# GpSimd clips the second result of a binary convolution block, and ScalarE rounds before it adds the final bias

### Which function is being tuned?

```python
def bconv3x3(x, w, stride=1):
    bx = binarize(x)
    bw = binarize(w)
    return jax.lax.conv_general_dilated(bx, bw, window_strides=(stride, stride), padding=[(1, 1), (1, 1)], dimension_numbers=('NCHW', 'OIHW', 'NCHW'))
...
x_act, x_idle = (x[:, :P], x[:, P:])
residual = x_act
out = bn(bconv3x3(x_act, w1, stride=1), bn1_gamma, bn1_beta, bn1_mean, bn1_var)
out = hardtanh(out + residual)
x_idle = x_idle + move0_bias[None, :, None, None]
out = channel_shuffle(jnp.concatenate([out, x_idle], axis=1))
x_act2, x_idle2 = (out[:, :P], out[:, P:])
residual = x_act2
out = bn(bconv3x3(x_act2, w2, stride=1), bn2_gamma, bn2_beta, bn2_mean, bn2_var)
out = hardtanh(out + residual)
x_idle2 = x_idle2 + move1_bias[None, :, None, None]
out = channel_shuffle(jnp.concatenate([out, x_idle2], axis=1))
```

### Which lines change?

GpSimd gets the clips of the second result for the first 30 images, in two halves: the lower one after `sum_low`, the upper one after `sum_up` and after VectorE has packed the signs of a later image. VectorE has these clips no more and sums the lower half before the upper. ScalarE rounds the second convolution of image c - 2 ahead of the final bias of image c - 3. The last two images keep their clips on VectorE.

```diff
--- before.py
+++ after.py
@@ -176,6 +176,8 @@
         low_summed = [sem(f"low_summed{k}") for k in (1, 2)]
         up_summed = [sem(f"up_summed{k}") for k in (1, 2)]
         clipped = [sem(f"clipped{k}") for k in (1, 2)]
+        clipped_low = sem("clipped_low")
+        clipped_half = sem("clipped_half")
         moved = sem("moved")
         lower_signs = sem("lower_signs")
         pass_added = sem("pass_added")
@@ -308,12 +310,12 @@
                 nc.vector.scalar_tensor_tensor(out=x_up, in0=bank_view(buffers(k, n)[0]), scalar=gain[:, k:k + 1], in1=x_up,
                                                op0=ALU.mult, op1=ALU.add).then_inc(up_summed[k], 1)
 
-            def clip(k, part, *sums):
+            def clip(k, part, *sums, signal=None):
                 for summed, n in sums:
 
                     dve.wait_ge(summed[k], n + 1)
                 nc.vector.tensor_scalar(part, part, high[:, k:k + 1], low[:, k:k + 1],
-                                        ALU.min, ALU.max).then_inc(clipped[k], 1)
+                                        ALU.min, ALU.max).then_inc(signal or clipped[k], 1)
 
 
             for k in (0, 1):
@@ -383,20 +385,14 @@
                     pack(1, before, reused=last is not None)
                 if last is not None:
                     tile = main[main_slot(it, c - 3)[0]]
+                    sum_low(1, tile, last)
                     if in_halves(last):
-
-                        sum_low(1, tile, last)
-                        clip(1, rows(tile, HROWS, HROWS), (low_summed, last))
-                        sum_up(1, tile, last)
-                        clip(1, rows(tile, 0, HROWS), (up_summed, last))
-                        continue
-
+                        clip(1, rows(tile, HROWS, HROWS), (low_summed, last), signal=clipped_half)
                     sum_up(1, tile, last)
-                    sum_low(1, tile, last)
+                    if in_halves(last):
+                        clip(1, rows(tile, 0, HROWS), (up_summed, last), signal=clipped_half)
                 if ahead is not None:
                     scale_lower(ahead)
-                if last is not None:
-                    clip(1, tile[:, :], (low_summed, last), (up_summed, last))
                 if ahead is not None:
                     pack(0, ahead)
                 if now is not None:
@@ -523,6 +519,8 @@
                     act_engine.wait_ge(pass_in[slot], turn * 16 + 16)
                     nc.scalar.activation(pass_tile[slot][:, :], pass_tile[slot][:, :], ACT.Identity,
                                          bias=pass_add).then_inc(pass_added, 1)
+                if before is not None and not is_last(before):
+                    round_low(1, before, reused=last is not None)
                 if last is not None:
                     tile = main[main_slot(it, c - 3)[0]]
                     parts = (rows(tile, HROWS, HROWS), rows(tile, 0, HROWS)) if in_halves(last) else (tile[:, :],)
@@ -530,14 +528,16 @@
                         if part == 1 and is_last(before):
 
                             round_low(1, before, reused=True)
-                        act_engine.wait_ge(clipped[1], ended(last, part))
+                        if in_halves(last):
+                            act_engine.wait_ge(clipped_half, ended(last, part) - (IMAGES - 2))
+                        else:
+                            act_engine.wait_ge(clipped_low, last + 1)
+                            act_engine.wait_ge(clipped[1], last + 1)
                         nc.scalar.activation(done, done, ACT.Identity,
                                              bias=clip_bias[:, 1:2]).then_inc(out_final, 1)
                         if in_halves(last):
                             act_engine.wait_ge(out_final, ended(last, part))
                             store_out(last, main_slot(it, c - 3)[0], (1 - part) * HROWS, HROWS)
-                if before is not None and not is_last(before):
-                    round_low(1, before, reused=last is not None)
                 if leaving is not None:
                     act_engine.wait_ge(pass_added, leaving + 1)
                     store_pass(leaving, pass_slot(it, c - 1)[0])
@@ -559,6 +559,21 @@
                 half = lanes[:, a * HALF:(a + 1) * HALF]
                 nc.gpsimd.affine_select(out=half, in_=half, compare_op=ALU.not_equal, fill=1.0,
                                         base=-a, pattern=[[-2, HALF]], channel_multiplier=1).then_inc(s_lanes, 1)
+
+            def clip_half(part, summed, n):
+                pool.wait_ge(summed[1], n + 1)
+                return nc.gpsimd.tensor_scalar(part, part, high[:, 1:2], low[:, 1:2], ALU.min, ALU.max)
+
+
+
+
+            pool.wait_ge(s_params, 1)
+            for n in range(IMAGES - 2):
+                tile = main[n % MAIN_SLOTS]
+                clip_half(rows(tile, HROWS, HROWS), low_summed, n).then_inc(clipped_low, 1)
+                if n + 4 < IMAGES:
+                    pool.wait_ge(packed_ready[0], n + 5)
+                clip_half(rows(tile, 0, HROWS), up_summed, n).then_inc(clipped[1], 1)
 
 
 def kernel(x, L0_conv_w1, L0_conv_w2, L0_conv_bn1_gamma, L0_conv_bn1_beta, L0_conv_bn1_mean, L0_conv_bn1_var,
```

### What does the profiler show before the change?

One profiled execution on the slowest core, in us unless ns is written; L12 is line 12 of the kernel. 1 busy time (PEld: TensorE's weight loads), 2 busy tenths in 40 slices (PEclk: granted clock), 3 DMA queues, 4 the chain that ended last, 5 costly groups with the idle time before them and its releaser, 6 DMA issues. The chain is left out here.

```text
span 534.9 us, 6874 instructions
## 1 busy us (share of the span) xinstructions
PE 453.1 (85%) x2560; PEld 250.3 (47%) x2560; DVE 493.9 (92%) x388; ACT 425.7 (80%) x228; POOL 1.3 (0%) x9
## 2 busy tenths in 40 slices
PE   0677998888888998888889988888899888888691
PEld 0333555444544554455445555445555544554340
DVE  5257899999999999999999999999999999999984
ACT  2356798888898888888988888889988888887644
POOL 0000000000000000000000000000000000000000
PEclk9977999999999999999999999999999999999897
DMA  8939989999999999999999999999999999988875
GB/s 293 432 125 337 345 313 431 356 392 425 422 427 419 421 423 406 424 431 418 429 424 419 418 422 414 427 428 424 426 426 415 424 431 429 416 313 329 289 302 223
DMA packets 24279, 206.79 MB, mean 387 GB/s; under 512 B 3280, under 2 KB 3280, under 8 KB 12240
## 3 DMA queue, kind: packets, MB, share of 16 engines
q1 hardware_dynamic: 12208, 103.95, 49.0%
q10 hardware_dynamic: 12064, 102.77, 45.6%
HBM read 103.95 MB, written 102.76 MB: 386 GB/s over the span
## 5 line engine op out<-in xcount | busy, mean ns | idle before, releaser
L417 PE MATMUL conv<-packed,signs 128*128 128x392 f16 x2304 | 419.8, 339 | 65.1 <-DVE main L308 43.9
L417 PEld LDWEIGHTS conv<-packed,signs 128*128 128x128 f16 x2304 | 225.8, 99 | 248.4 <-issue 84.9
L534 ACT ACTIVATE main<-main,t 128x3136 f32<-128x3136 f32 (+1 forms) x34 | 93.7, 2755 | 59.3 <-DVE main L315 59.3
L315 DVE TENSOR_SCALAR main<-main,t 128x3136 f32<-128x3136 f32 (+1 forms) x66 | 122.6, 1858 | 0.3
L308 DVE SCALAR_TENSOR_TENSOR main<-conv,t,main 128x1568 f32<-128x1568 f32 x64 | 118.1, 1845 | 4.6 <-PE conv L427 4.6
L300 DVE SCALAR_TENSOR_TENSOR main<-low_conv,t,main 128x1568 f32<-128x1568 f16 x64 | 117.9, 1843 | 2.4 <-ACT low_conv L474 2.4
L474 ACT ACTIVATE low_conv<-conv 128x1568 f16<-128x1568 f32 x64 | 93.9, 1467 | 22.1 <-PE conv L417 18.1
L515 ACT ACTIVATE high<-main,t 128x3136 f32<-128x3136 f32 x32 | 92.7, 2896 | 9.8 <-DVE main L315 9.8
L293 DVE TENSOR_TENSOR packed<-upper,lower 128x1680 f16<-128x1680 f16 x64 | 66.0, 1031 | 17.0 <-PE conv L417 14.0
L484 ACT ACTIVATE upper<-main,t 128x1624 f16<-128x1624 f32 x32 | 52.7, 1648 | 11.7 <-DMA main<-x 9.7
L427 PE MATMUL conv<-low_conv,unpack 128*128 128x392 f16 x256 | 52.8, 328 | 6.3 <-ACT low_conv L474 6.3
(11 more groups left out here) (34 smaller groups left out, 5.8 us busy)
## 6 DMA issues: line engine op xcount, KB each, us to landing
main<-x SPq DMA_DIRECT2D x32, 1568.0 KB, 12.4
out<-main ACTq DMA_DIRECT2D x30, 1568.0 KB, 12.7
pass<-x SPq DMA_DIRECT2D x32, 784.0 KB, 15.6
main<-x SPq DMA_DIRECT2D x32, 784.0 KB, 8.0
out<-high ACTq DMA_DIRECT2D x32, 784.0 KB, 9.7
out<-pass ACTq DMA_DIRECT2D x32, 784.0 KB, 8.3
out<-main ACTq DMA_DIRECT2D x4, 784.0 KB, 3.3
main<-w SPq DMA_DIRECT2D x2, 576.0 KB, 6.9
```

Source lines behind the costliest of these rows:

```text
L315: nc.vector.tensor_scalar(part, part, high[:, k:k + 1], low[:, k:k + 1], ALU.min, ALU.max).then_inc(clipped[k], 1)
L417: ins = nc.tensor.matmul(conv[b][:, chunk * BANK:chunk * BANK + CHUNK], signs[k][:, tap * P:(tap + 1) * P], window[:, :, 0:SIDE], start=(t ...
L534: nc.scalar.activation(done, done, ACT.Identity, bias=clip_bias[:, 1:2]).then_inc(out_final, 1)
```

### What were the times without the change?

| what | value |
|---|---|
| time, median of 3 | 537.24 us (533.65 to 537.52) |
| profiled execution: time, span | 536.71 us, 534.9 us |
| TensorE (PE) busy | 453.1 us, 85% |
| VectorE (DVE) busy | 493.9 us, 92% |
| ScalarE (ACT) busy | 425.7 us, 80% |
| GpSimd (POOL) busy | 1.3 us |
| ScalarE's final bias (L534): busy, idle before it | 93.7 us, 59.3 us, ended by VectorE's clip (L315) |
| TensorE's taps (L417): idle before them, ended by `sum_up` (L308) | 43.9 us |
| mixed load, 784 KB: median from issue to landing | 8.0 us |
| HBM read, written | 103.95 MB, 102.76 MB, 386 GB/s over the span |

### Faster or slower?

The kernel now needs 13.4% more time.

The changed kernel takes 610.12 us (603.35 to 612.87, 4 runs) beside 536.46 us for the kernel before. The ratio is 1.1337 with a 95% interval of 1.1267 to 1.1407; it leaves out the run of 612.87 us, which counts as slow, being over 1.5% above the fastest. The change costs about 73 us. The profiled execution took 603.35 us with a span of 601.6 us.

The account below looks back on a forecast made before the run. The prediction took a ring over ScalarE and TensorE of 16.2 us an image, beside 15.20 us before, as the bound; its 1.0 us plus 0.2 us for the later PSUM buffer make 36 us over about 30 images: 572 us, 562 to 584.

Parts of the forecast that it names:

- the term for the order of the sums: Lower half summed first on VectorE: TensorE gets its second PSUM buffer about 1.8 us later; 0.2 us an image allowed.
- the path through the mixed load: The later PSUM buffer's delay passes through the mixed load of 8.0 us, part hidden as the DMA load eases.
- ScalarE's ring: Second rounding, bias, signs, copy, first rounding, TensorE's take-off, last 20 products, next second rounding: 16.2 us, adding 1.0 us an image.
- GpSimd's part: GpSimd's clips start long before ScalarE needs them and cost nothing unless a half takes over 4 us.

### Why was the prediction right in its direction and wrong in its size?

The loss comes from the two changes of order and not from GpSimd. The main cause, and the one that the prediction took for nearly nothing: VectorE's second upper sum, which hands a PSUM buffer back to TensorE, was moved behind the lower sum, and this makes a ring over VectorE and TensorE longer than VectorE's work was. That exchange alone, in the kernel before, took it from 534.42 to 588.15 us. ScalarE's rounding ahead of the final bias on top of it gave 609.64 us, and the full change with GpSimd's clips took 610.12 us. So of the 75 us of both changes of order the exchange brings 54 us when it comes first and ScalarE's order another 21 us, and GpSimd's clip adds nothing that can be measured. The split depends on what is there already. Among kernels with GpSimd's clip, ScalarE's order added 35 us with the old order of the sums (556.46 to 591.70 us) and the exchange added 34 us with ScalarE's old order (556.46 to 590.08 us). ScalarE's new order alone in the kernel before was not tried, so it is not shown which of the two alone costs more.

**The step that failed is the term for the order of the sums.** The prediction saw that TensorE gets its second PSUM buffer about 1.8 us later and allowed 0.2 us an image for it, as a delay that passes through the mixed load. It was mis-sized: the exchange alone costs 53.7 us, or 1.8 us an image over about 30. On top of ScalarE's new order, where the prediction put it, it cost 18 us in kernels with GpSimd's clips (591.70 to 610.12 us), or 0.6 us an image, and some of its price there may be hidden by what those clips cost in the old order. The prediction took the path through the mixed load and did not sum the short way round: take-off, first upper and lower sum, upper signs, clip of the first result, lower signs, packing, second lower and upper sum, 16 taps, take-off. In the kernel before this is 14.0 us beside a step of 15.20 us, a slack of 1.2 us; the 1.77 us of the lower sum use it up, and the step becomes 15.78 us.

**TensorE's clock was not in the sum.** Before, TensorE waited 1.41 us ahead of these 16 taps and kept its upper level of 2.4 GHz, at a granted clock of 1.00 through the steady stretch. With the exchange it waits 2.0 us or more, and in 19 of 28 steps between 60 and 540 us the taps took over 4 us, mostly 4.53 instead of 2.91 us, at the lower level of 1.2 GHz for most of their time. These taps lie in the ring: steps with taps of 2.91 us take 15.78 us, and steps with taps of 4.53 us take 17.41 us. Of the 1.8 us an image, 0.6 are the longer ring, and 1.1 the longer taps (30.7 us over 28 steps). This split goes by steps of one kernel; the clock was not kept up in a kernel with ScalarE's old order. The Trainium skill, TensorE: Matmul & The Clock Gate, Part 1, says that a gate passes all or half of the pulses by how busy the array was of late. This trace agrees: the granted clock of a stretch with taps of 4.53 us is 0.70, that of one with taps of 2.91 us is 1.00.

**ScalarE's ring was right and 0.4 us too short.** The prediction made it rounding, final bias, two signs, copy, rounding, take-off, 20 taps: 16.2 us. Where nothing else interfered, with TensorE kept busy by extra products, the step was 16.62 us. What was missing is mainly the 0.65 us that ScalarE stands between the bias and the signs, while it waits for its own bias and issues the store. At 16.62 us a step, 1.42 us over the 15.20 before, this ring alone would cost about 43 us over 30 images, by estimate. Its price on top of the other ring is 21 us, less than the 30 us forecast for it; that the two rings share the take-off and so partly hide each other explains this, but was not tested by itself. So the direction was no luck: the ring that the prediction worked out is there.

**The mixed load costs steps of its own.** In the full change VectorE waits 16.1 us in 12 steps for that load; in one step, from 301.15 to 321.92 us, it waited 2.89 us and the step took 20.77 us. In that step TensorE also waited 4.97 us and its next taps took 4.91 us.

```profile
304.25 1.06 DVE L270 TENSOR_SCALAR upper<-main,t 128x1624 f16<-128x1624 f32 x1 [2.89 <-DMA main<-x]
...
312.23 0.50 SPq L222 DMA_DIRECT2D main<-x  x1
...
312.90 4.91 PE L413 MATMUL conv<-packed,signs 128*128 128x392 f16 x16 [4.97 <-DVE main L310]
```

From these upper signs over the clip and the copy to the issue of the next mixed load are 7.98 us (2.0 us of them the copy stands behind ScalarE's signs), and in this kernel such a load lands 4.7 to 9.5 us after its issue (median 5.9). By estimate that chain takes 12.7 to 17.5 us, so it binds in the steps whose load is slow. Keeping TensorE's clock up in the full change moved the time from 610.12 to 606.10 us only: VectorE's wait for the mixed load rose to 32.0 us. So the longer taps cost much with ScalarE's old order, by the steps above, and little in the full change.

**GpSimd's part was right.** The prediction had its clips cost nothing in the new order. They gain nothing either: VectorE's freed 1.91 us an image became a wait for the take-off, 105.3 us in all, beside 57.6 us with both orders changed and the clip left on VectorE. The time of those two kernels is the same, as the clip lies beside the 16 taps and not in the ring. With both orders put back, GpSimd's clip took 556.46 us, 22 us more than before: the packing beside its lower clip takes 2.31 us instead of 1.03, and the final bias waits for the upper clip.

### What carries over to other kernels?

Before two works of one engine are exchanged, sum every ring that goes through either of them, the shortest one too, and compare it with the present period; an exchange that moves no work cost 54 us here, since it put 1.77 us into a ring with 1.2 us of slack. Release a buffer that another engine waits for before work that nobody waits for. Work taken off the busiest engine gains only if the rings stay below the new period, so measure the reorderings that come with such a move by themselves, without the move.

### What did the runs show of the hardware?

In the kernel before, with a wait of 1.41 us ahead of the 16 taps in each step, TensorE stayed at its upper clock through the steady stretch. With the lower sum first alone and a wait of 2.0 us there, it lost it in 19 of 28 steps, and the following 16 products of 392 columns took 4.53 us instead of 2.91 us. The length of this wait alone doesn't decide it: in the full change with the upper sum put back first, TensorE waited 3.23 and 3.42 us ahead of these taps and they took 2.91 us, at a granted clock of 1.00. What does decide it, the runs don't show. A float32 clip of 128 x 1568 took GpSimd 1.65 us beside a sum out of PSUM, without any effect on that sum (1.84 us); beside the end of the scaling and a packing of two float16 tiles in SBUF the clip took 1.91 us and the packing 2.31 us instead of 1.03.
